# A decoder layer in split fp32: fillers that shift the start addresses of TensorE's tiles

### Which function is being tuned?

```python
x = x + attn(_layernorm(x), Wq, Wk, Wv, Wo)      # 16 heads of 64, rotary, causal
x = x + xattn(_layernorm(x), ctx, Wq, bq, Wk, bk) # softmax(q k^T) over ctx mixes the rows of x
x = x + ffn(_layernorm(x), gate, gate_up, down, similarity)

def ffn(x):                                        # 64 experts, 8 for each token
    top_val, top_idx = lax.top_k(softmax(x @ gate.T), 8)
    ...                                            # some experts are replaced by similar ones
    gu = lax.ragged_dot(x[tok], gate_up^T, group_sizes)     # 1024 -> 2 * 384
    y = lax.ragged_dot(silu(gate) * up, down^T, group_sizes) # 384 -> 1024
    out = zeros.at[tok].add(y * w[:, None])
```

### What was edited?

Five fillers of 64 or 96 bytes in each partition are declared between buffers, and `first_load`, a buffer of 4 bytes, is declared further back. No instruction is changed.

```diff
+    def gap(self, name, size):
+
+        self.sb(name, [P, size // 4])
+
...
         probs = [m.sb(f"probs{g}", [P, GQ, BANK * (g + 1)]) for g in range(S // BANK)]
-        first_load = m.sb("first_load", [2, 1])
+        m.gap("gap_pt", 64)
         x_tile = probs[1]
         pt_hi = m.sb("pt_hi", [P, 2, BANK], F32R)
         pt_lo = m.sb("pt_lo", [P, 2, BANK], F32R)
         out_t = m.sb("out_t", [P, 2, BANK])
+        first_load = m.sb("first_load", [2, 1])
...
+        m.gap("gap_wo", 96)
         wo_hi = m.sb("wo_hi", [P, HB, H], F32R)
         wo_lo = m.sb("wo_lo", [P, HB, H], F32R)
         xw_hi = m.sb("xw_hi", [P, CB, 2 * D], F32R)
         xw_lo = m.sb("xw_lo", [P, CB, 2 * D], F32R)
         bias = m.sb("xattn_bias", [P, 2])
         gate_sb = m.sb("gate_sb", [P, HB, E])
+        m.gap("gap_at", 96)
         at_hi = m.sb("at_hi", [P, TB, S], F32R)
         at_lo = m.sb("at_lo", [P, TB, S], F32R)
         split = m.sb("split", [P, 4, H], F32R)
...
         raw_w = m.sb("raw_w", [P, RING, HALF])
+        m.gap("gap_gu", 64)
         gu_hi = m.sb("gu_hi", [P, FB, HB * W], F32R)
         gu_lo = m.sb("gu_lo", [P, FB, HB * W], F32R)
         dn_hi = m.sb("dn_hi", [P, FB, H], F32R)
         dn_lo = m.sb("dn_lo", [P, FB, H], F32R)
         x_rows = m.sb("x_rows", [P, SUP, H + E + 1])
         xt_rows = m.sb("xt_rows", [P, H + E + 1])
+        m.gap("gap_xs", 64)
         xs_hi = m.sb("xs_hi", [P, HB, TOKENS], F32R)
         xs_lo = m.sb("xs_lo", [P, HB, TOKENS], F32R)
```

### Where does the old version spend its time?

One profiled execution on the slowest core, in us unless ns is written; L12 is line 12 of the kernel. 1 busy time (PEld: TensorE's weight loads), 2 busy tenths in 40 slices (PEclk: granted clock), 3 DMA queues, 4 the chain that ended last, 5 costly groups with the idle time before them and its releaser, 6 DMA issues.

```text
span 7565.3 us, 118513 instructions
## 1 busy us (share of the span) xinstructions
PE 7092.6 (94%) x37743; PEld 5853.3 (77%) x37744; DVE 3946.7 (52%) x7056; ACT 3416.2 (45%) x6382; POOL 1806.8 (24%) x1602
## 2 busy tenths in 40 slices
PE   7998998998997999992999999999999999999999
PEld 5777777777775877772888888888888888888887
DVE  5666666667665344436444444444444444444444
ACT  4666666666665122211443444444444443444443
POOL 1122122122110000001333333333333333333333
PEclk9999999999998999995999999999999999999999
DMA  2222222222222212221565555655555565566555
GB/s 73 55 66 59 54 65 62 52 66 62 55 51 84 98 62 67 76 76 43 150 184 164 161 152 156 177 162 166 160 159 166 161 163 161 161 164 173 156 159 150
DMA packets 313829, 875.34 MB, mean 116 GB/s; under 512 B 44128, under 2 KB 85600, under 8 KB 313568
## 3 DMA queue, kind: packets, MB, share of 16 engines
q0 software_dynamic: 98928, 365.58, 20.7%
q1 hardware_dynamic: 214640, 506.45, 20.6%
HBM read 614.84 MB, written 206.70 MB: 109 GB/s over the span
## 4 chain that ended last, share of the span: by engine, by line
PE 53%; DVE 0%; POOL 0%; issue 0%; DMA 0%; ACT 0%; DVEq 0%; POOLq 0%
PE ps_gu L1976 10%; PE ps_gu L1978 10%; PE ps_gu L1977 10%; PE ps_y L1976 5%; PE ps_y L1978 5%; PE ps_y L1977 5%; PE ps_xe L1996 3%; PE ps_xe L2005 1%; PE ps_l L1985 1%; PE ps_h L2088 0%; DVE logits L2250 0%; DMA x_rows<-rows,gather_s 0%; DVE xs_lo L2296 0%; DVE at_hi L2243 0%; POOL x_rows L1913 0%
## 5 line engine op out<-in xcount | busy, mean ns | idle before, releaser
L1976 PE MATMUL ps_gu<-xs_hi,gu_hi 128*128 128x512 f32 x3072 | 1213.8, 395 | 7.3 <-DVE gu_lo L2335 7.3
L1978 PE MATMUL ps_gu<-xs_hi,gu_lo 128*128 128x512 f32 x3072 | 1207.9, 393 | 0.0
L1977 PE MATMUL ps_gu<-xs_lo,gu_hi 128*128 128x512 f32 x3072 | 1205.2, 392 | 0.0
L1955 POOL TENSOR_TENSOR dn_lo<-raw_w,dn_hi 128x512 fp32r<-128x512 f32 x384 | 485.1, 1299 | 948.9 <-ACT dn_hi L2158 948.9
L1976 PEld LDWEIGHTS ps_gu<-xs_hi,gu_hi 128*128 128x128 f32 x3072 | 578.1, 188 | 130.5 <-DVE gu_lo L2335 7.7
L1977 PEld LDWEIGHTS ps_gu<-xs_lo,gu_hi 128*128 128x128 f32 x3072 | 578.4, 188 | 124.9
L1978 PEld LDWEIGHTS ps_gu<-xs_hi,gu_lo 128*128 128x128 f32 x3072 | 577.9, 188 | 124.8
L454 PE MATMUL ps_qkv<-xt_hi,w_hi 128*128 128x512 f32 x1512 | 619.5, 410 | 17.8 <-ACT proj L610 10.1
L1976 PE MATMUL ps_y<-dn_hi,hs_hi 128*128 128x512 f32 x1536 | 628.9, 409 | 0.0
L889 DVE TENSOR_TENSOR pt_lo<-ps_t,pt_hi 128x512 fp32r<-128x512 f32 (+3 forms) x768 | 425.2, 554 | 377.6 <-ACT pt_hi L710 373.1
L454 PE MATMUL ps_qkv<-xt_lo,w_hi 128*128 128x512 f32 x1512 | 609.1, 403 | 0.0
(11 more groups left out here) (331 smaller groups left out, 15535.7 us busy)
## 6 DMA issues: line engine op xcount, KB each, us to landing
raw_w<-w_gu SPq DMA_DIRECT2D x384, 512.0 KB, 4.1
raw_w<-w_down SPq DMA_DIRECT2D x192, 512.0 KB, 6.4
w_raw<-wqkv SPq DMA_DIRECT2D x192, 256.0 KB, 2.6
turned<-proj SPq DMA_DIRECT2D x512, 64.0 KB, 2.0
q_hi<-q_hi SPq DMA_DIRECT2D x128, 128.0 KB, 2.3
attn_out<-out_t POOLq DMA_DIRECT2D x128, 128.0 KB, 2.3
stage<-attn_out SPq DMA_DIRECT2D x32, 512.0 KB, 5.6
residual<-x SPq DMA_DIRECT2D x32, 512.0 KB, 4.5
```

The costliest lines, as they stand in the source:

```text
L1955: pool.tensor_tensor(dn_lo[:, f, a], raw_w[:, f, a], raw(dn_hi[:, f, a]), ALU.subtract).then_inc(dn_lo_ok, 1)
L1976: pe.matmul(out, a_hi, w_hi, start=first, stop=False)
L1977: pe.matmul(out, a_hi, w_lo, start=False, stop=False)
L1978: return pe.matmul(out, a_lo, w_hi, start=False, stop=last)
```

### How long did it take before?

| | |
|---|---|
| median of 3 runs | 7567.18 us |
| profiled execution, span | 7565.3 us |
| TensorE matmul, busy | 7092.6 us (94%), 37743 instructions |
| TensorE weight load, busy | 5853.3 us (77%) |
| VectorE, ScalarE, GpSimd, busy | 3946.7, 3416.2, 1806.8 us |
| between 4000 and 7000 us of the span | TensorE busy all 3000 us, granted clock 1.00 |
| matmuls into ps_gu, three terms | 1213.8 + 1207.9 + 1205.2 us |
| matmuls into ps_y, three terms | 628.9 + 606.8 + 606.2 us |
| matmuls into ps_qkv, three terms | 619.5 + 609.1 + 601.9 us |

### What was predicted before the run?

TensorE was taken as the bound. Terms of 9 us (ps_a) and 14 us (ps_y) made 23 us at most; only about 6 us of the first was counted, giving 7561 us, 8 times in 10 between 7535 and 7574 us.

### What happened to the run time?

The edit hardly moved the run time (+0.41%).

The changed kernel takes 7600.2 us (median of 4 runs, 7595.14 to 7604.27) against 7569.11 us before: a ratio of 1.0041, 95% interval 1.0027 to 1.0055. It is slower by 31 us. The profiled execution spans 7598.0 us.

The account below looks back on a forecast made before the run.

Parts of the forecast that it names:

- TensorE bounds every stage that the fillers touch.: Expert layers: no idle time ahead of the groups, matmuls without a gap, so only a shorter matmul brings the end nearer.
- Offset 64 alone has no fixed price.: Product into ps_b: streams at_hi and at_lo from byte 64 of 128, yet has the fastest pace read, 0.2273 us.
- Contention: Expert product into ps_y: 395 ns against 392 ns of ps_gu, held likelier due to other engines than to alignment.
- The held tiles show no price that I can separate.: Held tiles of the matmuls (gu at offset 64): no separable cost seen, so no gain counted from moving them.
- The term for ps_y: Expert product streaming dn_hi and dn_lo from offset 64: losing 3 ns on 4608 matmuls would give 14 us.
- The term for ps_a: Product streaming wo from offset 32: reaching ps_b's pace saves 6 ns on 1536 matmuls, 9 us; about 6 us counted.
- The rival: Expert tiles moved against VectorE, ScalarE and transfer writes: 1 to 2 ns more per ps_gu matmul, about 7580 us; slower 0.07.

### Why was the prediction wrong?

The prediction was 7561 us, 8 times in 10 within 7535 to 7574 us, with a chance of 0.07 for slower. It came out 31 us slower (1.0041, interval 1.0027 to 1.0055).

**The main cause.** What counts is the distance between the two operands of a matmul: the start of the streamed tile minus the start of the held one, modulo 256 bytes. In the experts the change moves gu and dn by 64 bytes, but xs and hs by 128. The distance thereby changes from 64 to 128 bytes in the first layer (into ps_gu) and from 192 to 128 in the second (into ps_y). A step is the time from the start of one matmul to the start of the next; at 128 a 512-column matmul of the first layer takes a step of 232.4 instead of 229.4 ns. Over 9216 matmuls that is 9216 x 3.0 = 28 us by the step, or 23.6 us by busy time; the blocks of 256 columns add 8.6 us of busy time, and the second layer returns about 2 us. By busy time this makes 30.0 us, and the expert stage grew by 31.4 us. A filler of 64 bytes ahead of xs alone, with gu left where it was, gave the same loss (7599.3 us), and the changed kernel with that distance set to 0 took 7535.26 us although its tiles began at the same even multiples of 64 bytes.

**"TensorE bounds every stage that the fillers touch."** Right for the stage that decided: TensorE's matmuls were busy in all 3969.52 us of the experts before and in all 4000.9 us after, so every nanosecond of a matmul reached the end.

**"Offset 64 alone has no fixed price."** Right, and stronger than it was put: with gu and xs shifted together by 64 bytes the kernel took 7564.96 us, no change (0.9986 to 1.0006).

**"Contention" for the 3 ns between the two layers: the step that failed.** The prediction asked of each tile where it begins, found that this did not explain the mean matmul of 392 ns in the first layer against 395 ns in the second, and put the rest down to other engines. The two tiles were never put side by side. ps_b, the fastest product (0.2273 us a step), has streamed and held tile at distance 0; ps_gu had 64, ps_y 192 and ps_a, the slowest, 224. The rows it rested on had ps_b ahead of ps_y and ps_a by the step, and ps_gu ahead of ps_y by the mean matmul. The sum therefore held no term for ps_gu, the product whose loss decided: 23.6 us more busy time. Contention could have been excluded from the same trace: 228.9 ns a step with the other engines idle, 229.1 ns with all busy.

On contention the Trainium skill's page "SBUF — State Buffer", section "Who interferes with whom", says that TensorE and ScalarE never wait on anyone for on-chip memory. By that page the steps should not depend on the other engines, and the trace agrees within 0.2 ns (228.9 against 229.1 ns).

**"The held tiles show no price that I can separate."** The price is not the held tile's own, and so could not be separated by looking at it alone; it comes with the pair. With gu left where it was and xs alone moved by 64 bytes, the first layer went from 229.4 to 232.3 ns a step.

**The term for ps_y, 14 us at most.** The term stood for the streamed dn reaching an even multiple of 64 bytes. ps_y gave about 2 us: its mean matmul went from 395 to 394 ns, its step from 233.1 to 232.5 ns. With 192 bytes ahead of xs alone, which makes the distance 0, the step fell to 229.0 ns, and the busy time of its three terms fell by 6.6 + 3.3 + 7.2 = 17.1 us. The gain existed, but not at the address that was filled to.

**The term for ps_a, 9 us at most and 6 expected.** It assumed that ps_a would come near the pace of ps_b once wo began at an even multiple. By the declared sizes its distance went from 224 to 128, not to 0, and its step from 233.0 to 232.6 ns, about the pace that 128 has in the experts (232.3 to 232.5 ns); in both kernels with the fillers of the mixing stage (the changed one, and the changed one with 192 bytes ahead of xs) it was 232.6 or 232.7 ns, in the five without them 233.0 to 233.1 ns. That is 0.4 ns on each of 1536 matmuls, 0.6 us. The three terms had 5.2 us less busy time, but they had 4.7 us less in a kernel that leaves this stage alone (192 bytes ahead of xs), and the mixing stage, 6.1 us shorter, varied by 6.6 us between kernels that leave it as it was. The 6 us are not shown.

**The rival, 1 to 2 ns more on each of 9216 matmuls into ps_gu.** Right in place and direction, short in size (3.0 ns), and given the wrong mechanism (the tiles against VectorE, ScalarE and the transfers): with VectorE, ScalarE and GpSimd idle, the changed kernel still takes 232.5 ns a step.

**What stays open.** That the mean pace goes with the distance between the two tiles is shown. It is not the whole story: at 64 most long runs of the first layer end at 229 ns a step, but 14 of 192 in the kernel before, and 34 of 192 with gu and xs shifted together, end at 233 ns, and nothing here shows what decides between the two. Why the distance matters is only argued: weight loads are busy in 3317.74 of the 3969.52 us of the experts, so TensorE reads the next held tile while it streams the current one, and two reads that stand in a certain relation could disturb each other. The recorded duration of a weight load, 188 to 189 ns in both layers, before and after the change, does not tell.

The Trainium skill's page "TensorE: Matmul & The Clock Gate", section "Step-by-step: what each phase is for", says of its two read ports: "Loading the next tile's weights doesn't steal SBUF read bandwidth from the running matmul." By that rule a shift of the held tile against the streamed one should cost nothing. The measured steps of 227.1 to 233.3 ns, with only the distance changed, do not fit it as a rule without exceptions, unless the disturbance lies elsewhere than in the reads; the measurement decides for the time.

### What carries over to other kernels?

Before a filler goes in, write down for each hot product the addresses of both operands and their difference, not only each one's alignment; a filler that sits between the two changes the difference, one ahead of both does not. In this kernel, with 512 columns in split float32, a difference of 0 modulo 256 bytes was best (227.1 ns a step into ps_gu), then 64, then 128 and 192; but 256-column products got slower at 0, so each shape has to be measured. Where an engine is busy all through a stage, a small price on its commonest instruction is paid in full: 1.3% on the step into ps_gu, about half of the stage, was most of the 0.8% by which the stage grew. The pace is best read from start to start in the timeline, since the recorded durations overlap.

### What did the runs show of the hardware that was not expected?

- The mean pace of back-to-back 512-column matmuls depends on the distance from held to streamed tile modulo 256 bytes: 227.1 to 229.0 ns at 0, 229.4 to 229.8 at 64, 232.3 to 232.5 at 128, 233.1 to 233.3 at 192. A further 256 bytes did not matter: 64 in one layer and 320 modulo 512 in the other had the same pace within 0.1 ns, and so had 128 and 384.
- At distance 64 a long run settles at one of two paces, 229 or 233 ns a step (178 and 14 of 192 runs in the kernel before).
- The order is another with 256 streamed columns: a mean duration of 276 to 278 ns at 192, 279 to 280 at 64, 281 to 282 at 128 and 283 at 0 (second and third term of the product).
- At distance 0 a run of matmuls into ps_gu that follows another kind of work mostly takes three to ten uneven steps (224 to 236 ns) and then settles at 226 to 227 ns; at 128 it never settles, but repeats a pattern of seven, and at 64 mostly one of three (about 226, 229 and 232 ns).
